# A lightning-attention and mixture-of-experts block on one core: scores and attention as neighbours on TensorE, a full-width counting product, and the low half of v on GpSimd

### What is the reference?

```python
x: (16, 256, 256); H = 32; D = 64
qkv = silu(x @ qkv_w.T)                        # q, k, v for 32 heads
aw  = einsum('bhid,bhjd->bhij', q, k) * decay  # causal, exp(-slope * (i - j))
attn = einsum('bhij,bhjd->bhid', aw, v)
attn = rmsnorm(attn) * norm_w
y = sigmoid(x @ gate_w.T) * attn @ out_w.T
x1 = layernorm(x + y)
logits = x1 @ router_w                         # 64 experts, 8 groups, the best 4 groups, top 6
w, ids = grouped_topk(sigmoid(logits) + bias)
moe = routed experts, at most 48 tokens of each 256-token sequence in one expert
shared = (silu(x1 @ ws_gate) * (x1 @ ws_up)) @ ws_down
out = layernorm(x1 + moe + shared)
```

### What was edited?

On PE a step goes from (q, scores, [squares, router or count], k, attention, v, output, gate) to (q, [transposes], k, scores, attention, v, output, [squares, router or count], gate), so that scores and attention follow each other and the small products stand between two full-width ones. The counting product of the router's mask uses all 128 columns instead of 64: its weights are two neighbouring blocks of the mask, and the results in the upper partitions are not read. The subtraction for v's low half goes from DVE to POOL, ahead of the sum of squares of the same step. ACT and DVE get another order in the step; the tail after the last sequence has functions of its own with the order that it had. In the diff the removed lines of the ACT and DVE steps, the tails of ACT, DVE and POOL, and some context are left out.

```diff
...
         masked = sb("masked", [P, NT, EXP])
         t8 = sb("t8", [P, NT, 8])
         mrep = sb("mrep", [P, NT, EXP])
-        mask = sb("mask", [P, NT, EXP], F16)
+        mask = sb("mask", [P, NT + 1, EXP], F16)
         wsel = sb("wsel", [P, NT, EXP])
         wsum = sb("wsum", [P, NT])
         wrec = sb("wrec", [P, NT])
...
         def has(g):
             return not isinstance(g, int) or 0 <= g < STEPS
-        def sequences(eng, step):
+        def sequences(eng, step, tail_step):
             for q in range(NQ):
                 step(0, q)
...
                 for q in range(NQ):
                     step(b, q)
             for q in range(NQ):
-                step(SEQS, q)
+                tail_step(q)
         def whole(h):
...
                                                    xr[:, t, c * P:(c + 1) * P], ident[:, :])
                 last.then_inc(s_T, 1)
-            def router(b):
+            def router(b, attended):
+                bank_free(attended)
                 pe.wait_ge(s_x1T, b)
                 for t in range(NT):
                     last = group(pC[:, t * EXP:(t + 1) * EXP],
...
             def count(b, attended):
                 bank_free(attended)
                 pe.wait_ge(s_mask, b)
-                nc.tensor.matmul(pC[0:EXP, 0:T], mask[:, 0, :], triu[:, 0:T], start=True, stop=False)
-                nc.tensor.matmul(pC[0:EXP, P:T], mask[:, 1, :], triu[:, 0:P], start=False, stop=True).then_inc(s_cum, 1)
+                nc.tensor.matmul(pC[:, 0:T], mask[:, 0:2, :], triu[:, 0:T], start=True, stop=False)
+                nc.tensor.matmul(pC[:, P:T], mask[:, 1:3, :], triu[:, 0:P], start=False, stop=True).then_inc(s_cum, 1)
             def unit_gate_up(j):
                 if j == 0:
...
             def bank_of_attention(b, q):
-                done = {2: s_sse, 4: s_th, 6: s_cume}.get(q)
+                done = {3: s_sse, 4: s_x1T, 5: s_th, 7: s_cume}.get(q)
                 if behind(b) and done is not None:
                     pe.wait_ge(done, b)
+            def tail_step(q):
+                b, g = SEQS, STEPS + q
+                if q == 0:
+                    scores(NQ - 1, g - 1)
+                    bank_of_attention(b, q)
+                    attention(NQ - 2, g - 2)
+                    output(b, NQ - 3, g - 3)
+                if q == 1:
+                    output(b, NQ - 2, g - 3)
+                    bank_of_attention(b, q)
+                    attention(NQ - 1, g - 2)
+                if q == 2:
+                    output(b, NQ - 1, g - 3)
+                    sum_squares(b, STEPS)
+                if q == 4:
+                    transpose_rows(b, STEPS)
+                    for u in BETWEEN.split():
+                        unit(u)
+                    router(b, STEPS)
+                if q == 5:
+                    pe.wait_ge(s_th, b)
+                    count(b, STEPS)
+                for u in TAIL[q].split():
+                    unit(u)
+
             def step(b, q):
                 g = b * NQ + q
-                tail = isinstance(b, int) and b == SEQS
-                if tail and q >= 2:
-                    if q == 2:
-                        output(b, (q - 3) % NQ, g - 3)
-                        sum_squares(b, STEPS)
-                    if q == 4:
-                        transpose_rows(b, STEPS)
-                        for u in BETWEEN.split():
-                            unit(u)
-                        router(b)
-                    if q == 5:
-                        pe.wait_ge(s_th, b)
-                        count(b, STEPS)
-                    for u in TAIL[q].split():
-                        unit(u)
-                    return
-                if has(g):
-                    project_q(b, q, g)
+                project_q(b, q, g)
+                if behind(b) and q == 4:
+                    transpose_rows(b, g - 2)
+                project_k(b, q, g)
                 if has(g - 1):
                     scores((q - 1) % NQ, g - 1)
-                if behind(b):
-                    if q == 2:
-                        sum_squares(b, g - 2)
-                    if q == 4:
-                        router(b)
-                    if q == 6:
-                        count(b, g - 2)
-                if has(g):
-                    project_k(b, q, g)
-                if tail and q == 1:
-                    output(b, (q - 3) % NQ, g - 3)
                 if has(g - 2):
                     bank_of_attention(b, q)
                     attention((q - 2) % NQ, g - 2)
-                if has(g):
-                    project_v(b, q, g)
-                if has(g - 3) and not (tail and q == 1):
+                project_v(b, q, g)
+                if has(g - 3):
                     output(b, (q - 3) % NQ, g - 3)
-                if has(g):
-                    project_gate(b, q, g)
-                if behind(b) and q == 3:
-                    transpose_rows(b, g - 1)
-                if tail:
-                    for u in TAIL[q].split():
-                        unit(u)
+                if behind(b):
+                    if q == 2:
+                        sum_squares(b, g - 1)
+                    if q == 4:
+                        router(b, g - 1)
+                    if q == 6:
+                        count(b, g - 1)
+                project_gate(b, q, g)
                 if isinstance(b, int) and b == 0 and q == NQ - 1:
                     pe.wait_ge(s_const, 16 * 8)
                     pe.wait_ge(s_tri, 1)
-            for b in range(SEQS + 1):
+            for b in range(SEQS):
                 for q in range(NQ):
                     step(b, q)
+            for q in range(NQ):
+                tail_step(q)
             pe.wait_ge(s_ids, 1)
...
                 wait(act, s_S, 2 * (g - 1))
                 bank = pA[:, :].rearrange("p (u n) -> p u n", u=2)
                 nc.scalar.activation(q32[:, :, :], bank, ACT.Silu, scale=1 / W_SCALE)
+
+            def high_q(q, g):
+                bank = pA[:, :].rearrange("p (u n) -> p u n", u=2)
                 nc.scalar.activation(qh[q % 2][:, :, :], bank, ACT.Silu, scale=1 / W_SCALE).then_inc(s_qe, 1)
             def act_k(q, g):
...
                 nc.scalar.activation(th[:, :, :].rearrange("p t n -> p (t n)"), pC[:, 0:NT * EXP], ACT.Tanh,
                                      scale=0.5).then_inc(s_th, 1)
...
+            def tail_step(q):
...
+
+            def step(b, q):
+                g = b * NQ + q
+                early = isinstance(b, int) and b == 0 and q + 1 < EARLY
+                if has(g - 1):
+                    act_gate((q - 1) % NQ, g - 1)
+                if isinstance(b, int) and b == 0 and EARLY <= q + 1 < NQ:
+                    split_weights(q + 1)
+                if behind(b) and q == 6:
+                    route_scores(b)
+                if has(g - 3):
+                    high_y(g - 3)
+                act_q(q, g)
+                if behind(b):
+                    if q == 4:
+                        evacuate_x1(b)
+                    if q == 7:
+                        running_counts(b)
+                high_q(q, g)
+                if early:
+                    split_weights(q + 1, (0, 1))
+                if has(g - 1):
+                    high_v((q - 1) % NQ, g - 1)
+                act_k(q, g)
+                if early:
+                    split_weights(q + 1, (2,))
+                if behind(b) and q == 7:
+                    carry_counts(b)
+                if has(g - 1):
+                    high_S(g - 1, 0)
+                if has(g - 2):
+                    squares(g - 2)
+                act_v(q, g)
+                if has(g - 1):
+                    high_S(g - 1, 1)
+                if behind(b):
+                    if q == 3:
+                        normed(b)
+                    if q == 4:
+                        evacuate_router(b)
+                if early:
+                    split_weights(q + 1, (3, PARTS))
+                if isinstance(b, int) and b == 0 and q == NQ - 1:
+                    act.wait_ge(s_const, 16 * 8)
+                    nc.scalar.activation(wshh[:, :, :], wsh, ACT.Copy, scale=W_SCALE).then_inc(s_wshh, 1)
             act.wait_ge(s_xin, 16)
             nc.scalar.activation(xh[:, 0:NC * T], xs[:, :], ACT.Copy).then_inc(s_xh, 1)
             split_weights(0)
...
+            sequences(act, step, tail_step)
             for u in TAIL[NQ].split():
                 unit(u)
...
                 dve.wait_ge(s_Sh, 2 * (h + 1 - WHOLE))
                 nc.vector.tensor_tensor(Sl[:, :, :], S[:, :, :], Sh[:, :, :], ALU.subtract).then_inc(s_Sl, 1)
-            def low_v(q, g):
-                if whole(g):
-                    return
-                dve.wait_ge(s_vh, g + 1 - WHOLE)
-                dve.wait_ge(s_C, g - 1)
-                nc.vector.tensor_tensor(vl[q % 2][:, :, :], v32[:, :, :], vh[q % 2][:, :, :], ALU.subtract).then_inc(s_vl, 1)
-
             def norm_sums(b):
                 f = (2 * W_SCALE) ** 2
...
```

(247 more changed lines are left out.)

35 lines of the change are left out of this document (27 added, 8 removed).

### What does the profiler show before the change?

How to read it: one execution, slowest core, us unless ns; L and a number is a source line. 1 busy time by engine, 2 the same in 40 slices (tenths; PEclk the granted TensorE clock), 3 DMA queues, 4 the chain that set the end, 5 groups by cost and what they waited for, 6 DMA issues and landing times.

```text
span 1373.4 us, 39715 instructions
## 1 busy us (share of the span) xinstructions
PE 1299.2 (95%) x15212; PEld 1083.1 (79%) x15212; DVE 1168.1 (85%) x2455; ACT 956.7 (70%) x1751; POOL 439.5 (32%) x292
## 2 busy tenths in 40 slices
PE   7999999999999999999999999999999999979850
PEld 5888888888888888888888888888888888865420
DVE  6989989898989898989989898989898999843227
ACT  7777777777777777777777777777777777644325
POOL 0222323332322333232233232322323232434554
PEclk9999999999999999999999999999999999999885
DMA  8500000000001010000000000001000000598958
GB/s 313 210 2 17 27 17 26 17 26 17 26 9 34 2 36 7 17 26 17 26 17 26 17 26 17 26 9 34 2 21 22 17 27 17 175 315 249 258 110 310
DMA packets 52679, 88.14 MB, mean 64 GB/s; under 512 B 5088, under 2 KB 32064, under 8 KB 51648
## 3 DMA queue, kind: packets, MB, share of 16 engines
q1 hardware_dynamic: 42368, 71.62, 15.6%
q0 software_dynamic: 4608, 7.08, 2.7%
q10 hardware_dynamic: 5568, 7.34, 1.5%
HBM read 60.71 MB, written 25.31 MB: 63 GB/s over the span
## 4 chain that ended last, share of the span: by engine, by line
PE 89%; DMA 5%; DVE 2%; issue 2%; ACT 1%; POOL 1%; SPq 0%; ACTq 0%; DVEq 0%; POOLq 0%
PE pA L526 25%; PE pB L526 24%; PE pO L623 12%; PE pC L610 10%; PE pS L588 10%; PE pC L526 2%; DMA sb_stage<-gather_rows,sb_gidx 2%; DMA sums<-sb_stage,sb_sidx 1%; DMA sb_W<-sums 1%; DMA sb_stage<-wprep 1%; PE pS L805 1%; PE pB L787 1%; PE pS L813 1%; PE pS L787 1%; PE pC L645 1%
## 5 line engine op out<-in xcount | busy, mean ns | idle before, releaser
L1540 POOL TENSOR_TENSOR sb_acc<-sb_acc,sb_sq 128x512 f32<-128x512 f32 x112 | 246.2, 2198 | 681.6 <-ACT sb_sq L912 681.6
L526 PE MATMUL pB<-sb_xh,sb_W 128*128 128x256 f16 x2048 | 350.7, 273 | 0.0
L526 PE MATMUL pB<-sb_xl,sb_W 128*128 128x256 f16 x1024 | 279.2, 273 | 0.0
L1149 DVE TENSOR_TENSOR sb_S<-pS,sb_D 128x1024 f32<-128x1024 f32 x250 | 231.6, 949 | 36.2 <-PE pS L588 35.5
L1155 DVE TENSOR_TENSOR sb_Shl<-sb_S,sb_Shl 128x1536 f16<-128x1536 f32 x122 | 220.1, 1804 | 2.4 <-ACT sb_Shl L901 2.4
L526 PEld LDWEIGHTS pB<-sb_xh,sb_W 128*128 128x128 f16 x2048 | 193.0, 99 | 31.6 <-issue 0.2
L901 ACT ACTIVATE sb_Shl<-sb_S 128x1024 f16<-128x1024 f32 x244 | 192.2, 835 | 12.2 <-DVE sb_S L1149 2.3
L526 PE MATMUL pA<-sb_xh,sb_W 128*128 128x256 f16 x1024 | 175.8, 274 | 5.6 <-DVE sb_W L1107 5.6
L526 PE MATMUL pA<-sb_W,sb_xh 128*128 128x256 f16 x1024 | 177.1, 275 | 3.2 <-ACT sb_qh L868 3.1
L623 PE MATMUL pO<-sb_Wo,sb_yh 128*128 128x256 f16 x1024 | 174.7, 273 | 1.5 <-DVE sb_yl L1128 1.5
L1128 DVE TENSOR_TENSOR sb_yl<-sb_y,sb_yh 128x512 f16<-128x512 f32 x128 | 161.5, 1262 | 2.1 <-ACT sb_yh L917 2.1
(11 more groups left out here) (231 smaller groups left out, 2653.8 us busy)
## 6 DMA issues: line engine op xcount, KB each, us to landing
sb_stage<-wprep SPq DMA_DIRECT2D x7, 1280.0 KB, 6.2
sb_W<-sums SPq DMA_DIRECT2D x16, 512.0 KB, 11.9
sb_W<-w_experts SPq DMA_DIRECT2D x16, 384.0 KB
gather_rows<-sb_xr SPq DMA_DIRECT2D x16, 320.0 KB, 2.3
sb_D<-w_experts SPq DMA_DIRECT2D x12, 384.0 KB
sb_xs<-xT SPq DMA_DIRECT2D x17, 256.0 KB, 2.8
sb_D<-decay SPq DMA_DIRECT2D x8, 512.0 KB, 7.4
sb_xn<-x SPq DMA_DIRECT2D x16, 256.0 KB, 2.9
```

The costliest lines, as they stand in the source:

```text
L526: last = nc.tensor.matmul(dst, a, m, start=(i == 0), stop=(i == len(terms) - 1), **kw)
L1149: nc.vector.tensor_tensor(scores_at(h)[:, :, a:z_], pS[:, :, a:z_], d[:, :, 0:z_ - a], ALU.mult).then_inc(s_Sm, 1)
L1540: nc.gpsimd.tensor_tensor(acc[:, :], acc[:, :], sq[:, :], ALU.add).then_inc(s_acc, 1)
```

### How long did it take before?

| | |
|---|---|
| time before, median of 3 runs | 1379.14 us (1378.43 to 1380.31) |
| time of the profiled execution | 1375.23 us |
| span in the profile | 1373.4 us |
| PE busy | 1299.2 us (95%) |
| DVE busy | 1168.1 us (85%) |
| ACT busy | 956.7 us (70%) |
| POOL busy | 439.5 us (32%) |
| chain that ended last | PE 89%, DMA 5%, DVE 2%, issue 2% |

### What was expected?

PE was taken to bound the attention. Fewer changes of tile shape were to save 12.7 us in the steps and 1.5 us at the count, about 14 together, less 2 us of new waits: 1367 us, between 1361 and 1380.

### What happened to the run time?

Run time stayed within half a per cent, down by 0.24%.

The changed kernel takes 1376.92 us, the median of 20 runs (1374.38 to 1379.13), against 1379.71 us of the kernel before in 20 runs beside it. The ratio is 0.9976, with a 95% interval from 0.9969 to 0.9984: faster by a quarter of a per cent, 2.8 us where 12 were forecast. The chain that ended last is PE for 84% of the span, DMA for 6%, DVE for 4% and issue for 3%.

The account below looks back on a forecast made before the run.

Parts of the forecast that it names:

- PE bounds the attention: Attention: PE busy for all 77 us of a stretch, so other orders on ACT and DVE gain nothing by themselves.
- Each change of tile shape loses 0.10 us: PE's step: scores and attention as neighbours leave three changes of four, 0.10 us in some 127 steps, 12.7 us.
- with the count 14: PE's full-width count loses one more shape change for 15 sequences, 1.5 us; with the steps' 12.7, about 14 us.
- New waits cost 2 us: Products of the squares, router and count stand later and may wait briefly for POOL or ACT; 2 us taken off.
- POOL's longer queue as the danger: Late sum of squares: PE stands 1.5 us in each of 15 sequences, 22 us, about 1387 us; slower overall 0.16.

### Why was the prediction wrong: the steady gain came, and both ends of the attention gave most of it back?

The main cause of the small outcome: the change took 16.7 us out of the steady steps and put 13.4 us into the two ends of the attention, 5.0 into the first sequence and 8.4 behind the last step. Together that is 3.3 us; the kernel got 2.8 us faster, from 1379.7 to 1376.9.

- *PE bounds the attention, so only time taken out of its stream counts.* Right for the steady steps: PE was busy for all of a stretch of 77 us before and after, although DVE lost 8 us of its 71 in that stretch. With k put back between scores and attention, and all else as changed, a sequence took 73.70 us instead of 72.70 (73.86 before) and the kernel 1391.6 us: the relief of DVE by itself shortened the steps by next to nothing. What was drawn from it, that another order on ACT and DVE counts for nothing, failed at the ends.
- *Each change of tile shape loses 0.10 us, and one less in a step is 12.7 us, with the count 14.* The mechanism and the size were right; it came out a little larger. A plain step went from 8.97 to 8.86 us, the step with the count from 9.25 to 9.03, a sequence from 73.86 to 72.70 us, 16.7 us in the part from step 8 to the last scores. Most of what is more than the 14 stands in the steps with the squares and the router, which gained some 0.09 us more than a plain one (the squares' step went from 9.42 to 9.22 us); the sum didn't have that. No run put the narrow count alone back. The Trainium skill says in "TensorEngine Tiling (Array Packing)", Key Properties, that changing the tiling mode drains TensorE. The trace agrees, with 0.15 us from the last scores to the first attention product where 0.05 is the rhythm.
- *New waits cost 2 us, in the small products that now stand later.* This is the step that failed, in its size and its place: 13.4 us at the two ends. The small products didn't wait in the steady steps: PE was busy for all 1050 us between 100 and 1150 us, before and after. But the sum took all 127 steps as equal, and read none of the first sequence nor of the end. The order of ACT and DVE, which the prediction priced at nothing because PE is the bound, made PE wait where it had been full or nearly so.
- *In the first sequence* ACT and DVE also split the weights. ACT's high half of y came behind 2.9 us of that split, and DVE stood 3.03 us for it in each of four steps, ahead of its own share of the split. PE was busy for 34.1 of 37 us there, 37.0 before. With the high half of y ahead of the split, in this sequence alone, PE was full again and the kernel took 1370.5 us, 6.4 less. In the traces 1.3 us of that lie ahead of the first scores, where this edit does nothing; with the weighting of the routed rows also put back, the same edit gave 4.0 us.
- *Behind the last step* the shared expert starts. Its tokens are loaded behind the store of the routed rows in one queue, and the rows' weighting had moved from step 6 to the end of step 7. PE stood 1.91 us for a low half of y behind the slow weighting (2.39 us instead of 0.40) and then 3.34 us for that load, and between the two waits the granted clock was 0.50 instead of 1.00, so that twelve products took 2.7 us instead of 1.3. With the weighting back in step 6 the kernel took 1369.1 us, 7.8 less; what each of the three was worth of that wasn't separated.
- *POOL's longer queue as the danger.* It didn't come. POOL's additions fell from 2.2 to 1.3 us in the mean and DVE's low halves of y from 1.26 to 0.70 us. Before, 71 of 100 additions overlapped such a low half, after it none of 101; that this is the cause is read from the traces, and no run tested it. The squares' sum held nothing up in the steady steps.

With the weighting back in step 6 and the high half of y ahead of the split together, the kernel took 1365.2 us, a ratio of 0.990 to before. That is close to the 1367 us forecast of the whole change: the change has the gain in it, and two places of its order hide most of it.

### What carries over to other kernels?

A new order for a loop is priced in three parts: the steady body, the turns where the engines carry other work as well (here the first sequence, with the weights), and the hand-over to what comes next. A bound that holds for most of the span says nothing of the rest: here 13.4 us at the ends took all but 3.3 of the 16.7 us won in the body. Before moving an operation later in the body, follow its result to the last turn: a store that is off the path in fifteen turns can stand ahead of the next stage's first load in the sixteenth.

### What did the runs show of the hardware that was not expected?

- Two weightings of 128x64 float32, 0.40 us together in the kernel before, took 2.39 us on DVE while POOL had operations under way from 1176.13 to 1179.44. The Trainium skill says in "SBUF — State Buffer", "SBUF: two separate sides", that DVE and GpSimd share a pair of ports by an exclusive lock, held for the whole instruction; the trace agrees with these 2.39 us, and in the steady sequences with a power of 128x2 on POOL that took 2.19 us instead of 0.70, begun 0.13 us behind a subtraction of 1.76 us on DVE. So the weightings cost six times their time here by where they stood. The additions and low halves that overlapped before and don't any more got 40% and 44% shorter in the mean.
- After PE had stood for 0.34, 1.42 and 1.91 us within six microseconds its next products started 0.21 us apart instead of 0.11, and the granted clock was 0.50 for them, the lower of its levels of 1.2 and 2.4 GHz. With the weighting in step 6, PE stood for 0.34 and 1.36 us before the same products, which then started 0.11 us apart at a clock of 1.00; so did those behind a later wait of 1.77 us.
